# Two wide mask matmuls a block of scores in place of four narrow ones

## What was changed

The mask tile holds four copies of each mask in place of two. One matmul for each bank writes all four heads, ahead of the first group's scores; no mask matmul stands between the two groups any more. The accumulation in a bank is closed by the last score of the second group. The wait on `half_scored` stays.

```diff
-        maskqb = sb("maskqb", [BQ, 1 + len(BORDERS), QUADS, BK], BF16)
+        maskqb = sb("maskqb", [BQ, 1 + len(BORDERS), 4, BK], BF16)
...
-            nc.gpsimd.tensor_copy(maskqb[:], maskq[:].unsqueeze(2).to_broadcast([BQ, 1 + len(BORDERS), QUADS, BK]))\
+            nc.gpsimd.tensor_copy(maskqb[:], maskq[:].unsqueeze(2).to_broadcast([BQ, 1 + len(BORDERS), 4, BK]))\
                 .then_inc(masks_ready, 1)
...
                     banks = score_banks.rearrange("p r (d b k) -> p r b d k", d=QUADS, b=2)
+                    for r in range(2):
+                        nc.tensor.matmul(score_banks[0:queries, r, :].rearrange("p (h k) -> p h k", h=4)[:, :, 0:keys], identb2[0:queries, 0:queries],
+                                         maskqb[0:queries, mask_no(*PHASES[p][:2], k), :, 0:keys], start=True, stop=False)
                     for b in range(2):
-
-                        for r in range(2):
-                            nc.tensor.matmul(banks[0:queries, r, b, :, 0:keys], identb2[0:queries, 0:queries],
-                                             maskqb[0:queries, mask_no(*PHASES[p][:2], k), :, 0:keys], start=True, stop=False)
                         if b:
                             pe.wait_ge(half_scored, 2 * (j + 1))
...
-                                                          stop=f == 1 and d == QUADS - 1, tile_position=(row, 0))
+                                                          stop=b == 1 and f == 1 and d == QUADS - 1, tile_position=(row, 0))
```

## The program it belongs to

```python
sim = jnp.einsum('bhwie,bhwje->bhwij', bq, bk2) * QK_SCALE     # 16 heads of 64, windows of 32
sim = jnp.where(mask, -jnp.finfo(sim.dtype).max, sim)
attn = jax.nn.softmax(sim, -1)
out = jnp.einsum('bhwij,bhwje->bhwie', attn, bv2)
```

## Where the time went without the edit

| | us |
|---|---|
| median, lowest and highest of 3 runs | 1246.99, 1186.94, 1272.62 |
| profiled execution, its own time | 1188.36 |
| its span (slowest core; the cores: 1171.5 to 1186.6) | 1186.6 |
| PE, PEld, DVE busy | 1002.7, 670.9, 775.5 |
| ACT, POOL busy | 524.5, 471.6 |

### Profiler output for the unedited kernel

One profiled execution on the slowest core, in us unless ns is written; L12 is line 12 of the kernel. 1 busy time (PEld: TensorE's weight loads), 2 busy tenths in 40 slices (PEclk: granted clock), 3 DMA queues, 4 the chain that ended last, 5 costly groups with the idle time before them and its releaser, 6 DMA issues. The chain is left out here.

```text
span 1186.6 us, 17537 instructions; the slowest of 8 cores (1171.5 to 1186.6 us)
## 1 busy us (share of the span) xinstructions
PE 1002.7 (85%) x6120; PEld 670.9 (57%) x6120; DVE 775.5 (65%) x1131; ACT 524.5 (44%) x984; POOL 471.6 (40%) x406
## 2 busy tenths in 40 slices
PE   6649889988997899956898988989989989897885
PEld 3335446544554455524666766677667677675664
DVE  2756775668576757534763878487877777843642
ACT  3414344434443444423542665365565465633431
POOL 1204763376336735552432445243443443421210
PEclk9969999989998999986885999698998899966765
DMA  7164116312631254224000003002103103000000
GB/s 197 27 153 96 27 48 130 72 27 49 126 67 27 65 109 103 36 63 88 1 2 1 1 10 81 1 1 35 56 2 61 30 1 78 13 2 0 1 1 4
DMA packets 79302, 56.16 MB, mean 47 GB/s; under 512 B 56976, under 2 KB 66286, under 8 KB 76782
## 3 DMA queue, kind: packets, MB, share of 16 engines
q1 hardware_dynamic: 79216, 55.05, 21.0%
HBM read 23.44 MB, written 0.13 MB: 20 GB/s over the span
## 5 line engine op out<-in xcount | busy, mean ns | idle before, releaser
L425 ACT ACTIVATE pt<-ps 128x460 f32<-128x460 f32 (+3 forms) x256 | 129.6, 520 | 214.9 <-PE ps L558 139.1
L351 POOL TENSOR_TENSOR keysum<-pt,keysum 128x460 f32<-128x460 f32 (+3 forms) x148 | 167.6, 1132 | 115.9 <-ACT pt L425 106.4
L672 DVE TENSOR_REDUCE mpart<-ps 128x1 f32<-128x1024 f32 (+3 forms) x128 | 139.9, 1115 | 84.6 <-PE ps L532 76.2
L1136 POOL TENSOR_TENSOR probs<-probs,rden_l 96x1024 f32<-96x1024 f32 (+4 forms) x50 | 88.6, 1772 | 242.4 <-DVE rden_l L1429 242.3
L1127 POOL TENSOR_TENSOR rot<-parts 128x384 f32<-128x384 f32 (+6 forms) x96 | 103.2, 1080 | 157.3 <-DVE parts L1398 156.9
L557 PE MATMUL ps<-qx,kx 128*128 128x460 f32 (+3 forms) x256 | 115.6, 451 | 18.4 <-ACT qm L443 10.6
L1281 PE MATMUL ps<-qk 32*96 32x128 f32 (+4 forms) x1600 | 123.8, 302 | 0.0
L576 PE MATMUL ps<-pt,vv 128*64 128x460 f32 (+3 forms) x512 | 113.1, 554 | 0.0
L532 PE MATMUL ps<-kx,qx 128*128 128x512 f32 (+3 forms) x256 | 89.4, 435 | 26.5 <-DVE parts L653 9.9
L1281 PEld LDWEIGHTS ps<-qk 32*96 32x96 f32 (+4 forms) x1600 | 99.8, 174 | 20.5 <-issue 12.2
L1238 PE MATMUL ps<-xa,shared_a 128*128 128x224 f32 (+12 forms) x384 | 89.9, 369 | 22.4 <-DVE xa L1380 6.8
(11 more groups left out here) (151 smaller groups left out, 1756.8 us busy)
## 6 DMA issues: line engine op xcount, KB each, us to landing
kx<-shared_a SPq DMA_DIRECT2D x24, 256.0 KB, 3.1
kx<-shared_b SPq DMA_DIRECT2D x24, 256.0 KB, 3.4
km<-shared_a SPq DMA_DIRECT2D x24, 256.0 KB, 4.0
shared_a<-in_Wqkv SPq DMA_DIRECT2D x24, 256.0 KB, 6.4
qx<-shared_c SPq DMA_DIRECT2D x64, 64.0 KB, 2.9
wv_l<-in_Wqkv SPq DMA_DIRECT2D x6, 512.0 KB, 6.3
wo_l<-in_Wo SPq DMA_DIRECT2D x6, 512.0 KB, 6.3
qm<-shared_c SPq DMA_DIRECT2D x32, 64.0 KB, 3.1
```

The lines of the kernel that those rows point to most:

```text
L351: nc.gpsimd.tensor_tensor(out, new, old, ALU.mult if first else ALU.add).then_inc(summed[False], 1)
L425: nc.scalar.activation(pt[:, (KB * n + kb) % PT_BUFFERS, q], score_bank(x)[:, q], ACT.Exp, scale=DH ** -0.5).then_inc(pt_ready, 1)
L672: nc.vector.tensor_reduce(mpart[:, h % 2, i, k:k + 1], slot(n)[:, 0:k1 - k0], AX.X, ALU.max)\
L1136: nc.gpsimd.tensor_tensor(buf, buf, rden[0:queries, j % 2, :].unsqueeze(2) .to_broadcast([queries, HEADS_AT_ONCE, keys]), ALU.mult).then_i ...
```

## Forecast, written ahead of the run

The prediction took PE to set the pace; about +0.15 us a block made +7.5 us over 50 blocks, cut by PE slack to +5, so the lowest time of 1186.94 us becomes 1192 us, range 1178 to 1262 us.

## Measured

Change in run time: -0.56%.

| us | before | after |
|---|---|---|
| median of 22 runs each | 1191.72 | 1183.86 |
| lowest run | 1184.42 | 1178.24 |
| ratio of the times, with its 95% interval | | 0.9944 [0.9925, 0.9963] |
| span of the profiled execution, slowest core | 1186.6 | 1177.4 |

The ratio compares undisturbed runs alone; the medians are over all runs, and in some of those one die ran at a lower clock. By the ratio, 0.56% or some 6.6 us of 1185 are gained, where a time 5 us longer was forecast.

The account below looks back on a forecast made before the run.

Parts of the forecast that it names:

- the sum: Per block, second gap near 0.35 us or perhaps 0.1 shorter, front likelier 0.2 longer: about +0.15 us, +7.5 over 50 blocks.
- PE sets the pace here: Where the change acts, from the twentieth slice on, PE is 8 or 9 tenths busy nearly everywhere; DVE's maxima await scores.
- the masks' columns aren't saved but moved: In each block's scores, 100 of 200 mask matmuls go but no columns: two of 512 stand for four of 256.
- the front: Masks ahead of a block's first score group, 0.32 us before: grows by at most another 0.32, likelier by 0.2.
- the 0.35 us from the second pair of masks to the second group's scores: Gap between a block's score groups: stays near 0.35 us where the wait ended last, elsewhere shrinks by perhaps 0.1.
- slack in PE: PE's slack before the softmax and transposes takes back some of the +7.5 us, leaving +5 us.
- The wider mask copy on GpSimd: Before the first scores, it runs once and adds at most some 2 us.
- The other side: Masks between the groups really hold PE up; the semaphore arrives sooner without them, saving 0.2 us a block: 1177 us.

## Afterwards

### Why the forecast of a small loss came out as a small gain

The main cause of the gain is TensorE's granted clock, not the masks. The kernel's local attention runs as 50 blocks, numbered from 0. Near 737 us, ahead of block 17, PE idles for 2.02 us and the clock falls to half. In the kernel before it stays there 23.9 us on seven of eight cores; in the changed one 13.7 us on all. From the start of block 17 to that of block 19 this is 27.1 us against 22.8: 4.3 us of the gain of about 6.6. What decides the length of this stretch is where the work stands in time when the clock falls. Block 17 starts 0.4 to 0.5 us after the fall before the change, and 0.7 to 0.9 us after it, because the seventeen blocks ahead had become a little longer. Three kernels show this:

- the kernel before with 0.35 us of repeated mask matmuls in two early blocks, and nothing taken away: ratio 0.9966 [0.9953, 0.9980], 22.75 us on seven cores
- the masks placed as in the changed kernel in blocks 0 to 16 alone: 0.9965 [0.9947, 0.9983], 22.8 us on all cores
- the masks so placed from block 17 on: 0.9991 [0.9974, 1.0008], 27.1 us on all cores.

And with 0.5 us of repeated masks the changed kernel lost 4 us again (a median of 1183.76 us against 1179.71 beside it), by low stretches at other places. The Trainium skill, "TensorE: Matmul & The Clock Gate", Part 1, says that the activity window behind the clock runs free and isn't reset when a kernel starts, so that the point of a transition depends on where in it the first matmul lands. The traces agree in kind: the kernel before, shifted by 0.35 us of added work, came back to full clock 10.2 us sooner.

The stretch at block 17 isn't the whole of it. With the masks moved from block 17 on alone, the slowest core was no quicker, but the mean core was 5 us shorter, with 153.5 us of its local layers at half clock against 165.6. The accounts of the whole change agree: 12.0 us less at half clock (165.6 to 153.6, means of eight cores) are worth an estimated 6 us at twice the speed, the blocks' own cost takes 1 to 2 us off, and the mean core's local layers were 4.8 us shorter.

The measured time lies within the forecast range of 1178 to 1262 us and within 2% of the time before, as was held likeliest. That is owed to the width of the range, which allowed for the spread of runs; the direction was wrong, and the sum had one term wrong and one cause missing.

Point by point:

- That PE sets the pace here was right: with 0.35 us of mask matmuls added to two early blocks, block 17 started some 0.3 us later (187.3 to 187.5 us after block 0 on seven of eight cores, against 187.0 to 187.2 on six of eight before).
- That the masks' columns aren't saved but moved was right, and so was the front: it was put at 0.2 us more a block, and measured 0.53 us against 0.32. The Trainium skill, "TensorE: Matmul & The Clock Gate", section "Back-to-back issue gap", puts the gap of an isolated matmul at full clock at its columns divided by 2.4 GHz and 2.5 ns more: an estimate of 0.22 us for the 512 columns moved, and the 0.21 us measured in this block agree.
- That the 0.35 us from the second pair of masks to the second group's scores would stay where the wait on the first group ended last was wrong, and this is the step of the sum that failed. The forecast took the end of the wait as fixed by the first group's scores. In fact the second group started 0.18 us sooner once no mask stood between (1.21 us after the first group in place of 1.39), although the wait showed in all 50 blocks. With four narrow masks ahead and no merging the second group came as soon (0.35 us after the start of the last score, as in the changed kernel; 0.51 before), so it is the place. What in PE makes the masks delay the second group was not isolated. A block thus costs 0.03 us more, not 0.15, and 50 blocks under 2 us, not 7.5.
- That slack in PE takes some of the loss back was not isolated by any run. The wider mask copy on GpSimd, put at up to 2 us, left no visible mark: block 0 begins at 547.4 to 553.2 us before and at 549.5 to 551.4 after.
- The other side, 1177 us because the masks between held PE up and 0.2 us a block is saved, had its first half right. The 0.18 us are saved in the gap, but the front takes them again. Its time lies close to the measured one by another cause, which is luck.
- The step that was missing is the clock. The page before shows its fall in the slice of 742 to 771 us (6 tenths, between slices of 9), and the forecast left the low stretches out. They were worth more than what the blocks themselves cost.

Not settled: the last 2 to 3 us of the slowest core's gain. The masks moved in the early blocks alone give 0.9965, the whole change 0.9944, and the two intervals overlap. The cores also differ in later low stretches: from block 42 to 47 the changed kernel takes 91.2 to 92.8 us, where most cores before take 92.9, and in the profile of before its slowest core alone fell to half clock for 6.8 us near 804 us. The masks moved from block 17 on show that these stretches depend on the later blocks' form; why on some cores more than on others is open.

### What to carry to other kernels

Where PE runs close to its pace and the granted clock falls and rises many times, a change worth less than half a per cent can't be judged by its time alone. Compare the length of the low stretches in both traces and the duration of the changed piece at equal clock, look at all cores and not only the slowest, and add a few harmless matmuls to the kernel before as a control. A matmul that is hidden under a wait may itself be part of that wait: what the wait becomes without it is to be bounded on both sides before it is called fixed. And busy time summed over a group (42.8 to 31.8 us of masks here) says little of what a piece costs; the starts of its neighbours do.

### What the runs showed of the hardware

The kernel before got 4 us faster by doing 0.35 us more work on TensorE, and the changed one lost 4 us by 0.5 us more. In stretches of seven to ten microseconds in which they differ, the granted clock was 0.50 to 0.55 in the slower kernel and 1.00 in the quicker.

After the same idle time of 2.02 us, the low stretch was 23.9 us long on the 15 cores, over the traces of all kernels here, whose block 17 began 0.35 to 0.54 us after the fall of the clock, and 13.7 us on the 44 whose block 17 began 0.67 to 1.32 us after it. On one of the 44 the clock fell a second time soon after.

Over these traces a core spent 142 to 175 us at half clock from the first masks of the local layers to their last scores, and the longer cores are mostly those with more of it: 165.6 us of 587.6 before, 153.6 of 582.8 after (means of eight cores).

Two matmuls of 512 columns in place of four of 256 saved 0.004 us a block, so the merging itself is worth nothing here.
